# Attention weights w_v, w_q and w_k loaded behind the context loop, whole, instead of in halves behind its pairs 1 to 6

## The chip, the cores and the metric

The kernel runs on one core of a Trainium2 chip. The metric is the device time of one execution in microseconds, and the figure compared is the median of several executions. All tensors are float32 in device memory; the large matrix products over the context run on pairs of reduced-precision parts of the float32 values (a high and a low part), so that each of them takes three matmuls.

## The reference

The program is one layer of a perceiver with 256 query rows of width 512:

```python
x = x + cross_attention(layernorm(x), ctx)    # ctx: 25088 rows of 512; gated, two directions
x = x + self_attention(layernorm(x), Wq, Wk, Wv, Wo)   # 16 heads of 64
x = x + experts(layernorm(x))                 # 32 routed experts, top 1, and a shared one
return x

def self_attention(x, Wq, bq, Wk, bk, Wv, bv, Wo):
    q, k, v = x @ Wq + bq, x @ Wk + bk, x @ Wv + bv     # W: 512 x 1024
    scores = where(allowed, q @ k.T / sqrt(64), -inf)
    return softmax(scores) @ v @ Wo
```

The weights that the change moves are Wv, Wq and Wk of the self-attention, 512 x 1024 each (2048 KB). An expert has a gate, an up and a down matrix of 2048 KB each.

## The kernel before

**Three stages.** First comes the context loop: the 25088 context rows are taken in 49 blocks of 512, two blocks to a *pair*, pairs numbered 0 to 23 and a last single block. Then comes a tail with the gate of the cross-attention and the self-attention. Last come the experts, whose weights stream through eight places in the on-chip memory (`tile_at`), first beside the shared expert's work (experts 0 to 11) and then in a loop.

**One pair of the context loop.** `ctt` is a block of the context with its columns on the partitions, `nat` the same block with rows on the partitions, 1024 KB each. TensorE makes the scores of both blocks from `ctt` (`scores`, L558 to L560), then the products of the *pair before* with `nat` (`pair_product`, L571 to L573), 96 matmuls in all for a pair. Between scores and products stand the exponentials on ScalarE (`pexp`), a 32x32 transpose on VectorE (`turned`), a trip through device memory that finishes the transpose (four stores `strips<-turned` and one load `pt<-strips`, 1024 KB each way, in the helper `spread`), and the split of `pt` in a high part (ScalarE, `pt_hi`, L1052) and a low part (VectorE, `pt_lo`, L1266). TensorE waits for `pt_lo` before it starts a product.

**The order of the transfers.** All transfers but the runtime's own are issued by SyncE (SP), in program order on one queue. A helper `pair(u)` issues those of a pair: `ctt` twice, `nat`, the four stores and the load of `spread`, and the second `nat`. Each waits for the semaphore that says that its buffer is free, and what stands behind a waiting issue waits too. `spread` itself waits for the stores to land before it issues the load of `pt` (L355). Pairs 1 to 6 are written out one by one, each with half a weight matrix behind it (L391); pairs 7 to 22 are a hardware loop (`Fori`, L393); pair 23 is written out.

**Behind the loop.** After the last scores SP issues `w_vs` and `w_gate1` (L397, L398, 1024 KB each), then waits for the last products (`end_products`) and issues expert 0's three matrices (L409) and the shared expert's (L417 to L421). Those go to other places of the memory than `w_v`, `w_q` and `w_k`, which lie in a part that the loop doesn't use after pair 0. TensorE waits once, ahead of the values (`values`, L757), for all six halves (`watt_loaded`, 96), then runs the values of the first rows, the queries (L531 and L778, with `w_q`), and the keys (`keys`, L763, with `w_k`).

Of the kernel before, what the change touches and what calls it, by code (L numbers as in the profile page):

```python
# [18 lines left out]
HC = D // P  # L19
# [3 lines left out]
NS = NB // 2  # L23
# [6 lines left out]
DA = NH * DK  # L30
# [40 lines left out]
def perceiver_layer(nc, a):  # L71
    with ExitStack() as ctx:
# [5 lines left out]
        def at(name, shape, dt, offset):  # L78
            return nc.alloc_sbuf_tensor_at(name, shape, dt, offset=offset)
# [129 lines left out]
        w_q = at("w_q", [P, HC, DA], F32, RINGB + 2 * 3 * WB)  # L209
        w_k = at("w_k", [P, HC, DA], F32, RINGB + (2 * 3 + 1) * WB)  # L210
        w_v = at("w_v", [P, HC, DA], F32, RINGB + (2 * 3 + 2) * WB)
# [20 lines left out]

        names = """
        x_loaded0 x_loaded1 cols_loaded rows_loaded wqc_loaded wks_loaded wkc_loaded wqs_loaded wvc_loaded sel_loaded
        wg2_loaded wg1_loaded wvs_loaded nat_loaded0 nat_loaded1 ctt_loaded0 ctt_loaded1 end_nat_loaded strips_stored pt_loaded watt_loaded wo_loaded
        gsh_loaded ush_loaded dsh_loaded
        tile_loaded0 tile_loaded1 tile_loaded2 tile_loaded3 tile_loaded4 tile_loaded5 tile_loaded6 tile_loaded7
        wr_loaded out_stored
# [18 lines left out]
        s = {n: ctx.enter_context(nc.semaphore(n)) for n in names}  # L257
# [56 lines left out]
        def chunks(w, n=P):  # L314
            return w.rearrange("(c p) n -> p c n", p=n)

        def runs(w):

            return w.rearrange("(p c) n -> p (c n)", c=HC)

        def flat(t):
            return t[:, :, :].rearrange("p c n -> p (c n)")
# [7 lines left out]
        def _(sp):  # L330
# [8 lines left out]
            def load_columns(b, par):  # L339
                sp.dma_start(ctt[par][:, :, :], chunks(a["ctx_t"])[:, :, bass.ds(b * BLK, BLK)]).then_inc(ctt_loaded[par], 16)  # L340

            def load_rows(b, dst, sem):
                sp.dma_start(dst[:, :, :], a["ctx_rows"][bass.ds(b * BLK, BLK), :].rearrange("(t p) d -> p t d", p=P)
                             ).then_inc(sem, 16)

            def spread(u):


                sp.wait_ge(s["turned_ready"], u * 2 + 2)
                for g in range(G):  # L350
                    sp.dma_start(strips.rearrange("(k j) g n -> j k g n", k=G)[:, :, g, :],  # L351
                                 turned[g * Q:(g + 1) * Q, :, :, :, :].rearrange("j k h w i -> j k (h w i)")
                                 ).then_inc(s["strips_stored"], 16)
                sp.wait_ge(s["strips_stored"], u * (16 * G) + 16 * G)
                sp.dma_start(pt[:, :, :, :, :].rearrange("p g h w i -> p (g h w i)"), strips.rearrange("p g n -> p (g n)")  # L355
                             ).then_inc(s["pt_loaded"], 16)

            def pair(u, last=False):

                sp.wait_ge(s["scores_ready"], u * 2 + 1)  # L360
                load_columns(u * 2 + 2, 0)
                sp.wait_ge(s["scores_ready"], u * 2 + 2)
                if last:
                    load_rows(NB - 1, end_nat, s["end_nat_loaded"])
                else:
                    load_columns(u * 2 + 3, 1)
                sp.wait_ge(s["products_done"], u * 2 - 1)
                load_rows(u * 2, nat[0], nat_loaded[0])
                spread(u)
                sp.wait_ge(s["products_done"], u * 2)  # L370
                load_rows(u * 2 + 1, nat[1], nat_loaded[1])
# [12 lines left out]
            sp.wait_ge(s["scores_ready"], 2)  # L384
            load_columns(3, 1)
            spread(0)
            half = HC // 2 * DA
            for u, dst, src, h in ((1, w_k, "w_k", 0), (2, w_k, "w_k", 1), (3, w_v, "w_v", 0), (4, w_v, "w_v", 1),
                                   (5, w_q, "w_q", 0), (6, w_q, "w_q", 1)):
                pair(u)  # L390
                sp.dma_start(flat(dst)[:, h * half:(h + 1) * half], runs(a[src])[:, h * half:(h + 1) * half]  # L391
                             ).then_inc(s["watt_loaded"], 16)
            with sp.Fori(7, NS - 1) as u:  # L393
                pair(u)
            pair(NS - 1, last=True)
            sp.wait_ge(s["scores_ready"], NB)
            sp.dma_start(w_vs[:, :, :], chunks(a["w_vs_t"])).then_inc(s["wvs_loaded"], 16)  # L397
            sp.dma_start(w_gate1[:, :, :], chunks(a["w_g_t"][0:D, :])).then_inc(s["wg1_loaded"], 16)  # L398


            def expert_weights(e):
# [103 lines left out]
        def _(pe):  # L505
# [14 lines left out]
            def transpose_tile(t, src, ready, sem):  # L520

                pe.wait_ge(ready, t + 1)
                for c in range(HC):
                    last = pe.transpose(ps[:, t, c * P:(c + 1) * P], every_fourth(src, t, c), ident[:, :])
                last.then_inc(sem, 1)

            def project_tile(t, out, w, act, outs, sem=None, every=1):

                for o in outs:
                    for c in range(HC):  # L530
                        last = mm(out[:, o, t * P:(t + 1) * P], w[:, c, o * P:(o + 1) * P], act[:, c, t * P:(t + 1) * P],  # L531
                                  start=(c == 0), stop=(c == HC - 1))
                    if sem is not None and o % every == every - 1:
                        last.then_inc(sem, 1)

            def by_chunk(k, n=HC):

                return ps[:, k:k + n // 2, :].rearrange("p b (h n) -> p (b h) n", n=NQ)
# [222 lines left out]
            def keys(o):  # L761
                for c in range(HC):
                    last = mm(ps[:, k_bank[o], (o % 2) * NQ:(o % 2 + 1) * NQ], w_k[:, c, o * P:(o + 1) * P], a_t[:, c, :],  # L763
                              start=(c == 0), stop=(c == HC - 1))
                last.then_inc(s["ka_in_psum"], 1)

            pe.wait_ge(s["at_ready"], 1)
            pe.wait_ge(s["watt_loaded"], 96)
            for n in range(2):
                values(0, n)  # L770
            transpose_tile(1, an, s["an_ready"], s["at_in_psum"])
            pe.wait_ge(s["z_ready"], 2)
            project_tile(0, by_chunk(2, AC), w_q, a_t, range(AC // 2))
            pe.wait_ge(s["at_ready"], 2)
            project_tile(1, by_chunk(2, AC), w_q, a_t, range(AC // 2), s["qa_in_psum"])
            for o in range(AC // 2, AC):
                for c in range(HC):
                    last = mm(by_chunk(2, AC)[:, o, :], w_q[:, c, o * P:(o + 1) * P], a_t[:, c, :],  # L778
                              start=(c == 0), stop=(c == HC - 1))
                last.then_inc(s["qa_in_psum"], 1)  # L780
            for o in range(4):
                keys(o)
            pe.wait_ge(s["qa_ready"], AC)
# [923 lines left out]
```

## Time and profile before

| | |
|---|---|
| median of three executions | 1167.31 us (1166.6 to 1172.64) |
| the profiled execution: its time | 1165.06 us |
| the profiled execution: its span | 1163.3 us |
| TensorE busy | 1038.4 us, 89% of the span |
| VectorE busy | 618.1 us, 53% |
| ScalarE busy | 372.8 us, 32% |
| moved by DMA | 381.48 MB, 328 GB/s over the span |

The span is the time from the first to the last instruction of the core. Busy times of engines overlap, so they are not parts of a sum. A time below such as 582.92 counts from the start of the span.

### The profile page before, as it was taken

The page shows a single profiled execution, that of the slowest core. Times are in us where ns is not written, and L with a number is a line of the kernel's source. Part 1 is how long each engine was busy: PE and PEld are TensorE (multiplying, and loading weights), DVE is VectorE, ACT ScalarE, POOL GpSimd, SP SyncE. Part 2 cuts the span into 40 slices and gives each one's busy share as a digit, 9 for nine tenths or more (in the row PEclk, how much of TensorE's full clock was granted, in tenths as well). Part 3 has the DMA queues.
Part 4 walks back from the last instruction along what each step waited for, and adds up shares of the span by engine and source line. Part 5 has one row for each costly group of instructions (what it writes and reads, how often), then busy time and mean ns, then how long its engine had stood idle before and what let it go on. Part 6 is the DMA issues. An engine that isn't in the chain of part 4 may idle for free.

```text
span 1163.3 us, 16777 instructions
## 1 busy us (share of the span) xinstructions
PE 1038.4 (89%) x6736; PEld 714.6 (61%) x6736; DVE 618.1 (53%) x977; ACT 372.8 (32%) x546; POOL 3.5 (0%) x20
## 2 busy tenths in 40 slices
PE   9999999999999999999999999999887666667666
PEld 8867878878888888888866756454432222222223
DVE  4457878878878878878854365222121111111112
ACT  2444456546546556546433252000000000000000
POOL 1000000000000000000000000000000000000000
PEclk9999999999999999999999999999997898997989
DMA  9548799887888887888859435999999999999997
GB/s 347 188 145 301 284 350 349 305 297 282 286 296 284 285 303 278 286 298 282 287 193 384 145 145 230 428 425 425 426 426 426 428 428 428 428 428 429 426 429 308
DMA packets 91122, 381.48 MB, mean 328 GB/s; under 512 B 5584, under 2 KB 6224, under 8 KB 74064
## 3 DMA queue, kind: packets, MB, share of 16 engines
q1 hardware_dynamic: 91088, 381.00, 84.1%
q8 instruction: 25, 0.41, 0.1%
q14 instruction: 9, 0.07, 0.0%
HBM read 355.29 MB, written 25.69 MB: 327 GB/s over the span
## 4 chain that ended last, share of the span: by engine, by line
DMA 47%; PE 27%; DVE 17%; SPq 4%; ACT 2%; issue 2%; DVEq 0%; ACTq 0%
DMA deep<-in_r_down 23%; DMA strips<-turned 11%; DMA pt<-strips 9%; DVE nat_lo L1261 4%; DVE turned L1288 4%; PE ps L984 4%; DVE pt_lo L1266 4%; SPq L351 3%; DMA wide<-in_r_up 3%; DVE st L1273 2%; ACT pt_hi L1052 2%; PE ps L544 2%; PE ps L970 2%; PE ps L964 1%; DMA nat<-in_ctx_rows 1%
## 5 line engine op out<-in xcount | busy, mean ns | idle before, releaser
L558 PE MATMUL ps<-ctt_hi,q_hi 128*128 128x512 f32 x392 | 153.7, 392 | 0.0
L560 PE MATMUL ps<-ctt_hi,q_lo 128*128 128x512 f32 x392 | 152.6, 389 | 0.0
L559 PE MATMUL ps<-ctt_lo,q_hi 128*128 128x512 f32 x392 | 152.5, 389 | 0.0
L571 PE MATMUL ps<-nat_hi,pt_hi 128*128 128x512 f32 x368 | 143.8, 391 | 3.9 <-DVE pt_lo L1266 3.9
L573 PE MATMUL ps<-nat_hi,pt_lo 128*128 128x512 f32 x368 | 143.3, 389 | 0.0
L572 PE MATMUL ps<-nat_lo,pt_hi 128*128 128x512 f32 x368 | 143.3, 389 | 0.0
L1205 ACT ACTIVATE sg<-ps 128x256 f32<-128x256 f32 x32 | 12.3, 384 | 388.0 <-PE ps L964 388.0
L1602 DVE TENSOR_TENSOR hh<-sg,ps 128x256 f32<-128x256 f32 x32 | 13.5, 421 | 227.7 <-PE ps L970 227.7
L984 PE MATMUL ps<-deep,hh_t 128*32 128x512 f32 x496 | 77.9, 756 | 54.9 <-DMA deep<-in_r_down 53.6
L1256 DVE TENSOR_TENSOR ctt_lo<-ctt,ctt_hi 128x2048 fp32r<-128x2048 f32 x49 | 111.0, 2289 | 18.6 <-ACT ctt_hi L1044 18.2
L1048 ACT ACTIVATE nat_hi<-nat 128x2048 fp32r<-128x2048 f32 x48 | 92.1, 1918 | 79.4 <-DMA nat<-in_ctx_rows 79.4
L1261 DVE TENSOR_TENSOR nat_lo<-nat,nat_hi 128x2048 fp32r<-128x2048 f32 x48 | 109.9, 2289 | 9.2 <-ACT nat_hi L1048 6.9
L970 PE MATMUL ps<-wide,xg 128*32 128x256 f32 x1024 | 67.3, 407 | 45.3 <-DMA wide<-in_r_up 45.3
L1044 ACT ACTIVATE ctt_hi<-ctt 128x2048 fp32r<-128x2048 f32 x49 | 92.9, 1922 | 30.0 <-DMA ctt<-in_ctx_t 30.0
L1052 ACT ACTIVATE pt_hi<-pt 128x1024 fp32r<-128x1024 f32 x48 | 48.2, 1052 | 135.2 <-DMA pt<-strips 135.2
L1266 DVE TENSOR_TENSOR pt_lo<-pt,pt_hi 128x1024 fp32r<-128x1024 f32 x48 | 56.6, 1222 | 56.0 <-ACT pt_hi L1052 56.0
L558 PEld LDWEIGHTS ps<-ctt_hi,q_hi 128*128 128x128 f32 x392 | 73.6, 188 | 15.6 <-issue 0.5
L559 PEld LDWEIGHTS ps<-ctt_lo,q_hi 128*128 128x128 f32 x392 | 73.6, 188 | 15.6 <-issue 0.5
L560 PEld LDWEIGHTS ps<-ctt_hi,q_lo 128*128 128x128 f32 x392 | 73.6, 188 | 15.3
L571 PEld LDWEIGHTS ps<-nat_hi,pt_hi 128*128 128x128 f32 x368 | 69.1, 188 | 20.6 <-issue 6.4
L970 PEld LDWEIGHTS ps<-wide,xg 128*32 128x32 f32 x1024 | 32.7, 115 | 76.8 <-DMA wide<-in_r_up 55.9
L573 PEld LDWEIGHTS ps<-nat_hi,pt_lo 128*128 128x128 f32 x368 | 69.1, 188 | 14.5
(281 smaller groups left out, 1257.4 us busy)
## 6 DMA issues: line engine op xcount, KB each, us to landing
wide<-in_r_gate SPq DMA_DIRECT2D x32, 2048.0 KB, 26.0
wide<-in_r_up SPq DMA_DIRECT2D x32, 2048.0 KB, 27.4
deep<-in_r_down SPq DMA_DIRECT2D x31, 2048.0 KB, 25.8
ctt<-in_ctx_t SPq DMA_DIRECT2D x49, 1024.0 KB, 7.9
nat<-in_ctx_rows SPq DMA_DIRECT2D x48, 1024.0 KB, 7.4
strips<-turned SPq DMA_DIRECT2D x96, 256.0 KB, 5.1
pt<-strips SPq DMA_DIRECT2D x24, 1024.0 KB, 4.8
w_gate<-in_w_g_t SPq DMA_DIRECT2D x2, 1024.0 KB, 13.6
```

Of the source, the lines that this page charges most:

```text
L558: mm(o, qh, ctt_hi[par][:, c, :], start=(c == 0), stop=False)
L559: mm(o, qh, ctt_lo[par][:, c, :], start=False, stop=False)
L560: last = mm(o, ql, ctt_hi[par][:, c, :], start=False, stop=(c == HC - 1))
L571: mm(o, p_hi[:, w, :], n_hi[:, t, :], start=(first and t == 0), stop=False)
L572: mm(o, p_hi[:, w, :], n_lo[:, t, :], start=False, stop=False)
L573: last = mm(o, p_lo[:, w, :], n_hi[:, t, :], start=False, stop=(final and t == KT - 1))
L970: last = mm(ps[j * SLOT:(j + 1) * SLOT, 1, 0:GW], xg[:, c, :], up_w[:, c, j * GW:(j + 1) * GW], start=(c == 0), stop=(c == HC - 1))
L984: last = mm(ps[j * SLOT:(j + 1) * SLOT, 3, :], hh_t[:, m, :], down_w[:, m, :], start=(m < JG), stop=(m >= IC - JG))
L1044: act.activation(ctt_hi[par][:, :, :], ctt[par][:, :, :], ACT.Copy).then_inc(s["ctt_hi_ready"], 1)
L1256: dve.tensor_tensor(ctt_lo[par][:, :, :], ctt[par][:, :, :], ctt_hi[par][:, :, :].bitcast(F32), ALU.subtract).then_inc(s["ctt_lo_ready"], 1)
L1261: dve.tensor_tensor(lo[:, :, :], src[:, :, :], hi[:, :, :].bitcast(F32), ALU.subtract).then_inc(s["nat_lo_ready"], 1)
L1266: dve.tensor_tensor(pt_lo[:, half, :, :].rearrange("p w (g i) -> p w g i", g=G), pt[:, :, half, :, :].rearrange("p g w i -> p w g i"), pt_ ...
```

## The change

The loads of `w_v`, `w_q` and `w_k` leave pairs 1 to 6. Those pairs join the hardware loop, which now covers pairs 1 to 22. The three matrices are loaded whole, behind `w_vs` and `w_gate1`, before SP waits for the last products. Each has a semaphore of its own, and TensorE waits for `w_v` ahead of the values, for `w_q` ahead of the queries and for `w_k` ahead of the keys.

```diff
-        ... strips_stored pt_loaded watt_loaded wo_loaded
+        ... strips_stored pt_loaded wv_loaded wq_loaded wk_loaded wo_loaded
             spread(0)
-            half = HC // 2 * DA
-            for u, dst, src, h in ((1, w_k, "w_k", 0), (2, w_k, "w_k", 1), (3, w_v, "w_v", 0), (4, w_v, "w_v", 1),
-                                   (5, w_q, "w_q", 0), (6, w_q, "w_q", 1)):
-                pair(u)
-                sp.dma_start(flat(dst)[:, h * half:(h + 1) * half], runs(a[src])[:, h * half:(h + 1) * half]
-                             ).then_inc(s["watt_loaded"], 16)
-            with sp.Fori(7, NS - 1) as u:
+            with sp.Fori(1, NS - 1) as u:
                 pair(u)
             pair(NS - 1, last=True)
             sp.wait_ge(s["scores_ready"], NB)
             sp.dma_start(w_vs[:, :, :], chunks(a["w_vs_t"])).then_inc(s["wvs_loaded"], 16)
             sp.dma_start(w_gate1[:, :, :], chunks(a["w_g_t"][0:D, :])).then_inc(s["wg1_loaded"], 16)
+            sp.dma_start(flat(w_v), runs(a["w_v"])).then_inc(s["wv_loaded"], 16)
+            sp.dma_start(flat(w_q), runs(a["w_q"])).then_inc(s["wq_loaded"], 16)
+            sp.dma_start(flat(w_k), runs(a["w_k"])).then_inc(s["wk_loaded"], 16)
...
             pe.wait_ge(s["at_ready"], 1)
-            pe.wait_ge(s["watt_loaded"], 96)
+            pe.wait_ge(s["wv_loaded"], 16)
             for n in range(2):
                 values(0, n)
             transpose_tile(1, an, s["an_ready"], s["at_in_psum"])
             pe.wait_ge(s["z_ready"], 2)
+            pe.wait_ge(s["wq_loaded"], 16)
             project_tile(0, by_chunk(2, AC), w_q, a_t, range(AC // 2))
...
+            pe.wait_ge(s["wk_loaded"], 16)
             for o in range(4):
                 keys(o)
```

SP's queue in the context loop, before: pair 1 and the start of pair 2 as they are written out, from the first `ctt` of pair 1 on.

```order
21 L340 DMA ctt_111<-in_ctx_t 128x4x512
22 L340 DMA ctt_112<-in_ctx_t 128x4x512
23 L343 DMA nat_117<-in_ctx_rows 128x4x512
24 L351 DMA strips<-turned 32x4x512 x4
25 L355 DMA pt<-strips 128x2048
26 L343 DMA nat_118<-in_ctx_rows 128x4x512
27 L391 DMA w_k<-in_w_k 128x2048
28 L340 DMA ctt_111<-in_ctx_t 128x4x512
```

The same place after the change: the body of the hardware loop, run for pairs 1 to 22 (ISA and REGISTER_ALU rows set up the loop and its addresses).

```order
24 L340 DMA ctt_111<-in_ctx_t 128x4x512
25 L340 ISA
26 L340 DMA ctt_112<-in_ctx_t 128x4x512
27 L367 REGISTER_ALU
28 L343 ISA
29 L343 DMA nat_117<-in_ctx_rows 128x4x512
30 L351 DMA strips<-turned 32x4x512 x4
31 L354 ISA
32 L355 DMA pt<-strips 128x2048
33 L343 ISA
34 L343 DMA nat_118<-in_ctx_rows 128x4x512
35 L387 REGISTER_ALU
```

Between the second `nat` of a pair and the first `ctt` of the next no weight stands any more.

SP's queue behind the loop, before: from the last `nat` of pair 23 to the attention's output weight.

```order
84 L343 DMA nat_118<-in_ctx_rows 128x4x512
85 L397 DMA w_vs<-in_w_vs_t 128x4x512
86 L398 DMA w_gate_150<-in_w_g_t 128x4x512
87 L409 DMA wide_158<-in_r_gate 128x4096
88 L409 DMA wide_159<-in_r_up 128x4096
89 L409 DMA deep_168<-in_r_down 128x4096
90 L417 DMA wd_shared<-in_s_down 128x8x512
```

The same place after the change.

```order
42 L343 DMA nat_118<-in_ctx_rows 128x4x512
43 L391 DMA w_vs<-in_w_vs_t 128x4x512
44 L392 DMA w_gate_150<-in_w_g_t 128x4x512
45 L393 DMA w_v<-in_w_v 128x4096
46 L394 DMA w_q<-in_w_q 128x4096
47 L395 DMA w_k<-in_w_k 128x4096
48 L406 DMA wide_158<-in_r_gate 128x4096
49 L406 DMA wide_159<-in_r_up 128x4096
```

Three rows of 2048 KB have come in between `w_gate1` and expert 0's first matrix.

TensorE's rows of the attention after the change, where it first uses the three matrices (`a_t` is the normalized input, transposed).

```order
402 L754 MATMUL ps<-w_v,a_t 128x512 [waits wv_loaded,at_ready]
403 L754 MATMUL ps<-w_v,a_t 128x512 x7
...
406 L528 MATMUL ps<-a_t,w_q 128x128 [waits wq_loaded,z_ready]
407 L528 MATMUL ps<-a_t,w_q 128x128 x15
408 L528 MATMUL ps<-a_t,w_q 128x128 [waits at_ready]
409 L528 MATMUL ps<-a_t,w_q 128x128 x15
410 L776 MATMUL ps<-a_t,w_q 128x256 x16
411 L760 MATMUL ps<-a_t,w_k 128x256 [waits wk_loaded]
```

The matmuls and their order are those of before; the first one that uses each matrix carries a wait for it, where before the first of them all waited for `watt_loaded`.

## Rows read from the trace of the kernel before

**Rows 1.** The page's line of moved data: GB/s in 40 slices of 29.1 us.

```profile
GB/s 347 188 145 301 284 350 349 305 297 282 286 296 284 285 303 278 286 298 282 287 193 384 145 145 230 428 425 425 426 426 426 428 428 428 428 428 429 426 429 308
```

**Rows 2.** The chain of waits in order of time: start us, us, what.

```profile
823.05 34.17 DMA wide<-in_r_up
```

**Rows 3.** Busy time by stretch (count), granted clock, DMA share, GB/s: inside the loop.

```profile
240.00:560.00 320.00, 320.00 (x1412) 264.76 (x1412) 272.70 (x298) 183.58 (x223) 0.00 (x0) 1.00 0.82 288
```

**Rows 4.** What TensorE waited for, 85 to 300 us: total, times, longest.

```profile
PE ps L571 <- DVE pt_lo L1266: 3.9, 3, 1.9
```

**Rows 5.** SP's timeline (start us, us): first nat of pairs 1, 2, 9 and 23; last half.

```profile
87.81 0.37 SPq L343 DMA_DIRECT2D nat<-in_ctx_rows  x1
...
110.41 0.37 SPq L343 DMA_DIRECT2D nat<-in_ctx_rows  x1
...
209.67 0.50 SPq L391 DMA_DIRECT2D w_q<-in_w_q  x1
...
267.39 0.37 SPq L343 DMA_DIRECT2D nat<-in_ctx_rows  x1
...
572.04 0.37 SPq L343 DMA_DIRECT2D nat<-in_ctx_rows  x1
```

**Rows 6.** SP's timeline: the stores and the load of pairs 3, 7 and 12.

```profile
134.16 3.40 SPq L351 DMA_DIRECT2D strips<-turned  x4
143.33 0.34 SPq L355 DMA_DIRECT2D pt<-strips  x1
...
223.51 3.51 SPq L351 DMA_DIRECT2D strips<-turned  x4
...
232.47 0.34 SPq L355 DMA_DIRECT2D pt<-strips  x1
...
333.77 2.85 SPq L351 DMA_DIRECT2D strips<-turned  x4
341.22 0.34 SPq L355 DMA_DIRECT2D pt<-strips  x1
```

**Rows 7.** Busy time by stretch, 1 us each, columns as in rows 3.

```profile
133.00:134.00 1.00, 1.00 (x6) 0.84 (x5) 1.00 (x2) 1.00 (x1) 0.00 (x0) 1.00 1.13 406
...
267.00:268.00 1.00, 1.00 (x6) 0.81 (x6) 1.00 (x2) 1.00 (x2) 0.00 (x0) 1.00 0.16 61
```

**Rows 8.** SP's timeline behind the loop: last nat of pair 23, w_vs, expert 0.

```profile
580.61 0.43 SPq L343 DMA_DIRECT2D nat<-in_ctx_rows  x1
582.92 0.38 SPq L397 DMA_DIRECT2D w_vs<-in_w_vs_t  x1
...
605.56 0.35 SPq L409 DMA_DIRECT2D wide<-in_r_gate  x1
```

**Rows 9.** Busy time by stretch behind the loop, columns as in rows 3.

```profile
590.00:597.00 7.00, 7.00 (x37) 5.88 (x36) 6.47 (x9) 3.04 (x3) 0.00 (x0) 1.00 0.42 160
597.00:604.00 7.00, 7.00 (x35) 5.79 (x34) 3.50 (x5) 0.60 (x1) 0.00 (x0) 1.00 0.00 0
...
611.00:618.00 7.00, 7.00 (x20) 3.24 (x19) 1.57 (x3) 1.38 (x2) 0.00 (x0) 1.00 1.00 426
```

**Rows 10.** Timeline of TensorE: first matmuls with w_v, w_q, w_k and a shared weight.

```profile
625.11 7.03 PE L757 MATMUL ps<-w_v,a_t 128*128 128x512 f32 x16
...
632.44 7.31 PE L531 MATMUL ps<-a_t,w_q 128*128 128x128 f32 x64
...
646.50 10.52 PE L763 MATMUL ps<-a_t,w_k 128*128 128x256 f32 x48
...
712.85 1.56 PE L880 MATMUL ps<-y_t,wg_shared 128*128 128x256 f32 x6
```

**Rows 11.** Timeline at the loop's end: split of the last nat, and the last block.

```profile
588.41 1.91 ACT L1048 ACTIVATE nat_hi<-nat 128x2048 fp32r<-128x2048 f32 x1
...
594.77 1.22 DVE L1408 TENSOR_TENSOR end_pt_lo<-ps,end_pt_hi 128x1024 fp32r<-128x1024 f32 x1
...
596.72 0.39 PE L688 MATMUL ps<-end_nat_hi,end_pt_hi 128*128 128x512 f32 x1
```

More of the change, by code:

```diff
@@ L234, in perceiver_layer @@
         x_loaded0 x_loaded1 cols_loaded rows_loaded wqc_loaded wks_loaded wkc_loaded wqs_loaded wvc_loaded sel_loaded
-        wg2_loaded wg1_loaded wvs_loaded nat_loaded0 nat_loaded1 ctt_loaded0 ctt_loaded1 end_nat_loaded strips_stored pt_loaded watt_loaded wo_loaded
+        wg2_loaded wg1_loaded wvs_loaded nat_loaded0 nat_loaded1 ctt_loaded0 ctt_loaded1 end_nat_loaded strips_stored pt_loaded wv_loaded wq_loaded wk_loaded wo_loaded
         gsh_loaded ush_loaded dsh_loaded
```

## The prediction

> **What bounds the kernel now.** I first read where the time of the last stage comes from, since a gain early in the program counts only if it is still there at the end. From the 26th slice on DMA moves 425 to 429 GB/s without a break until the last slice [rows 1], and the chain of waits runs from 823 us on through the landing of expert weights [rows 2]. That stage starts when TensorE has left the attention and frees the first places of the expert weights, and from there its length is a number of bytes at a fixed rate. So the end comes as much earlier or later as TensorE reaches the experts. In the tail and in the context loop TensorE leads.
>
> Then the loop. Between 240 and 560 us TensorE is busy for 320.00 of 320 us, at the full granted clock, with DMA at a share of 0.82 and 288 GB/s [rows 3]. The reader is to see in this that a pair can't be shorter there. Its length is read from SP's issues of the first `nat` of each pair, which waits for the product before: 267.39 for pair 9 and 572.04 for pair 23 are 14 periods of 21.76 us [rows 5]. The early pairs are longer: from 110.41 (pair 2) to 267.39 (pair 9) 156.98 us pass in 7 periods, where 7 x 21.76 are 152.32. **The stretch in which the halves are loaded costs 4.7 us more than the same work costs later.** That is what this change could give back. The period ahead of it, 87.81 to 110.41, is 22.60 and so 0.84 too long as well [rows 5], but the stores that made it late were issued before any half; it isn't counted.
>
> What takes the time is shown in part by TensorE's waits: 3 times for `pt_lo`, 3.9 us in all, the longest 1.9 [rows 4]. `pt_lo` stands at the end of the trip through device memory. From the first store to the issue of `pt`, which waits for all four stores, pair 3 took 143.33 - 134.16 = 9.17 us and pair 7 232.47 - 223.51 = 8.96; pair 12, the slowest of pairs 8 to 23, took 341.22 - 333.77 = 7.45 [rows 6]. With the stores some 1.5 us late or more, TensorE waits: the two long waits are those of pairs 3 and 7. In the microsecond ahead of pair 3's stores DMA still moved 406 GB/s, ahead of pair 9's only 61 [rows 7]. A pair moves six times 1024 KB, or seven with a half; with seven the engines don't run dry before the stores come, and these queue behind older work. The last half was issued at 209.67, inside the queue that pair 7's stores met [rows 5].
>
> **The change part by part.**
>
> Removed from pairs 1 to 6: six issues, 1024 KB each. Pairs 2 to 8 then have the traffic of pairs 9 to 23. The two long waits go: of the 3.9 us of waits [rows 4] pair 1's may hold the 0.84 of its own period, so the two make at least 3.1 of the 4.7. The other 1.6 are the matmuls' restart behind each wait and small delays in periods without a wait, both of the same cause; I take two thirds of them, since I can't see each. Lower end 0 (the stores stay late), upper end 4.7, taken value 3.1 + 1.1 = 4.2 us.
>
> Pairs 1 to 6 in the hardware loop: SP has address rows more per pair. The 14 periods of rows 5 ran with them and TensorE never idle, so their price is 0, hidden by the same slack. From below nothing is won by it either.
>
> Added behind the loop: 6144 KB, 6.29 million bytes. SP issued `w_vs` at 582.92 and had nothing to issue until 605.56 [rows 8]. In the stretch from 590 to 597 DMA was down to a share of 0.42, and from 597 to 604 it moved nothing [rows 9]. `w_gate1` must have landed at about 590 + 0.42 x 7 = 593 us. From there the three matrices come at 426 GB/s, the rate of 611 to 618 [rows 9]: 4.9 us each, so `w_v` at about 598, `w_q` 603, `w_k` 608. TensorE first needs them at 625.1, 632.4 and 646.5 [rows 10]: 27, 29 and 38 us of room. Price 0. The cover is the tail's own work; were it gone, each matrix would cost its 4.9 us. At 160 GB/s, the low mean of 590 to 597, they would take 39 us and `w_k` would land at 632, still ahead of 646.5, but `w_v` at 606 and `w_q` at 619 too. So even this bound is 0.
>
> The Trainium skill, page DMA: Bandwidth & Descriptors, section Bandwidth, speaks against such packing: it says that device memory gives one core about 358 GB/s. By it the three would take 17.6 us in place of 14.8 (an estimate from that page). The trace's 426 GB/s are above it, and by either the price is 0.
>
> Moved past: expert 0's three matrices and the shared `wd`, issued at 605.56 [rows 8], now stand behind some 2.5 us of `w_k`. The shared gate's first matmul is at 712.85 [rows 10], and what SP issues after 646 finds an empty queue as before, so nothing of the expert stage's start moves by it. The two new waits of TensorE find their semaphores full; what is queued behind them is the attention, and it loses nothing.
>
> **Sum.** 4.2 us off the profiled execution's 1165.06 gives 1160.9. The median of the runs, 1167.31, is 2.25 us above that execution; the same off it gives 1163.1 us, 0.36% faster. What a measurement here can tell from no change is about 0.5%, 5.8 us, so I forecast **no difference that can be told**, a little on the fast side.
>
> **The rivals.**
>
> *The stores stay late* (no gain). Pairs 4, 5 and 6 had halves too and no wait, and pair 7 is the first of the hardware loop: its lateness might be the loop's start, which now falls on pair 1, or chance. For it: not each half brought a wait. Against it: 16 later pairs, none late, and pair 3 was written out. If only the longest wait goes, the gain is about 1.9 us [rows 4], 1165.4; if none, 1167.3.
>
> *All comes back and more.* With the queue emptier, the wait of pair 1's stores (0.84 us) may shrink, or the executions whose median is compared may have had more late stores than the profiled one, being 2.25 us longer. Then up to 4.7 + 2.3 = 7 us, 1160.3.
>
> *The last `nat` comes late* (slower). It is issued at 580.61 [rows 8], was being split at 588.41, and the chain behind it (its low part, that of the last block, then `end_pt_lo` from 594.77 to 595.99) ends 0.7 us before TensorE starts the last block at 596.72 [rows 11]. If the engines served the transfers in parallel and not in order, the three new ones would take bandwidth from it. Shared evenly among six, what it lacks at 585 (some 0.7 of its million bytes) needs 4.2 million bytes at about 410 GB/s, 10 us: landed at 595, 6.6 us late, 5.9 us lost, net 1.7 slower, 1169.0. Served last of all it would land near 604 and cost 15, 1178. It decides from a landing 0.7 + 4.2 = 4.9 us late, about 593.3. Against it: `w_vs` and `w_gate1` were behind it already and `nat` was there in under 8 us.
> The Trainium skill, same page, section Queues, rings and completion order, says that each DMA engine takes one queue's descriptors in ring order, with nothing ordering the 16 engines among each other. By that rule this rival falls, and the trace agrees so far.
>
> *`w_v` late*: 27 us of room; would need 8 MB to take twice the time. Under 1 in 50.
>
> **How the numbers follow.** Gain of 3 to 5 us: 0.60. Less gain, the first rival: 0.22. More than 5 us: 0.11, two thirds of it over 5.8. Slower by the last `nat` or another wait in the tail: 0.07, half of it over 0.5%. Hence faster 0.08, same 0.88, slower 0.04. The range: the first two cases give 1162.3 to 1167.3; executions differ by about a microsecond at the median, which takes it to 1160.8 to 1168.0.
>
> **What would show it.** In the profile after, the period from the first `nat` of pair 2 to that of pair 9 is 152.5 to 153.5 us in place of 156.98, and the stores of pairs 3 and 7 take under 7.6 us. TensorE's waits for `pt_lo` before 300 us fall from three to one, that of pair 1. DMA is busy from 593 to about 608 less the gain, and TensorE has no wait on `w_v`, `w_q` or `w_k`. The expert stage keeps its length. I am wrong if the waits for `pt_lo` are still there in pairs without a half, if TensorE idles ahead of the last block, or if the loop gives back its 4 us and the end doesn't.

## The result

The changed kernel takes 1162.68 us (median of 9 executions, 1160.61 to 1165.29), the kernel before beside it 1167.81 (1164.0 to 1172.64): the medians are 5.1 us apart. The ratio is 0.9952, 95% interval 0.9934 to 0.997, which is 5.6 us with an interval from 3.5 to 7.7. In a later comparison on another occasion (told below) the ratio was 0.9974, interval 0.9959 to 0.9989, and the medians were 2.6 us apart. The two intervals overlap between 0.9959 and 0.997. The forecast was 1163.1 us.

The profiled execution of the changed kernel spans 1160.0 us, that of before 1163.3. SP's timeline shows where the first 4.6 of the difference come from: the first `nat` of pairs 1, 2, 9 and 23, to be read beside [rows 5].

```profile
87.05 0.37 SPq L343 DMA_DIRECT2D nat<-in_ctx_rows  x1
...
109.90 0.37 SPq L343 DMA_DIRECT2D nat<-in_ctx_rows  x1
...
262.31 0.37 SPq L343 DMA_DIRECT2D nat<-in_ctx_rows  x1
...
567.07 0.37 SPq L343 DMA_DIRECT2D nat<-in_ctx_rows  x1
```

From pair 2 to pair 9 pass 262.31 - 109.90 = 152.41 us, where it was 156.98. The period ahead of them is 22.85 (22.60 before), and the 14 behind take 304.76 (304.65 before). TensorE's waits between 85 and 300 us, to be read beside [rows 4], and the one behind the loop:

```profile
PE ps L568 <- DVE pt_lo L1265: 0.8, 1, 0.8
...
PE ps L685 <- DVE pt_lo L1265: 1.6, 1, 1.6
```

Of the three waits for `pt_lo` the one of pair 1 is left. The stores of pairs 3 and 7, on the timeline, beside [rows 6]:

```profile
133.20 2.00 SPq L351 DMA_DIRECT2D strips<-turned  x4
140.05 0.34 SPq L355 DMA_DIRECT2D pt<-strips  x1
...
220.28 3.18 SPq L351 DMA_DIRECT2D strips<-turned  x4
227.28 0.34 SPq L355 DMA_DIRECT2D pt<-strips  x1
```

They take 6.85 and 7.00 us, where they took 9.17 and 8.96. In the microsecond ahead of pair 3's stores DMA moves 66 GB/s where it moved 406 [rows 7]; the same view shows the two stretches behind the loop, full now where DMA idled before [rows 9]:

```profile
132.00:133.00 1.00, 1.00 (x6) 0.81 (x5) 1.00 (x2) 1.00 (x1) 0.00 (x0) 1.00 0.18 66
590.00:597.00 7.00, 7.00 (x33) 5.79 (x32) 5.03 (x11) 0.00 (x0) 0.00 (x0) 1.00 1.03 440
597.00:604.00 7.00, 7.00 (x28) 4.56 (x27) 1.49 (x2) 0.60 (x1) 0.00 (x0) 1.00 0.94 386
```

The view of DMA issues gives the landing of the three matrices (last column, us from issue to landing), and the timelines their issues and TensorE's first use [rows 8, 10]:

```profile
w_v<-in_w_v SPq DMA_DIRECT2D x1, 2048.0 KB, 14.8
w_q<-in_w_q SPq DMA_DIRECT2D x1, 2048.0 KB, 19.1
w_k<-in_w_k SPq DMA_DIRECT2D x1, 2048.0 KB, 22.1
```

```profile
578.94 0.57 SPq L393 DMA_DIRECT2D w_v<-in_w_v  x1
579.55 1.84 SPq L394 DMA_DIRECT2D w_q<-in_w_q  x1
581.43 0.60 SPq L395 DMA_DIRECT2D w_k<-in_w_k  x1
```

```profile
620.52 7.03 PE L754 MATMUL ps<-w_v,a_t 128*128 128x512 f32 x16
```

`w_v` lands at 578.94 + 14.8 = 593.7, `w_q` at 598.7, `w_k` at 603.5; the values start at 620.52 with no wait.

Added up over the profiled executions: the start-up was 0.8 us shorter, pair 1's period 0.3 longer, the seven periods 4.6 shorter, the rest of the loop 0.1 longer, the tail from pair 23 to the issue of expert 2's first matrix (703.45 before, 698.86 after) 0.4 longer, and the expert stage from there 1.3 longer (461.1 where it was 459.9). The sum is the 3.3 us between the spans. The last item is not of the change: the same stretch took 460.7 to 461.3 in six other kernels of this study, three of which load the weights in the loop, 460.8 in a second profile of the kernel before and 460.0 in a second one of the changed kernel.

### The profile page after: what moved, and what is told of

Read it like the earlier page. It is cut to its first block, busy times and chain, and to the rows that moved or that the text cites. A ratio compares the mean times of both kernels' runs of the same rounds, so it can differ in the third digit from the quotient of the medians.

```text
span 1160.0 us, 16853 instructions
## 1 busy us (share of the span) xinstructions
PE 1033.0 (89%) x6736; PEld 713.5 (62%) x6736; DVE 617.7 (53%) x977; ACT 372.1 (32%) x546; POOL 3.5 (0%) x20
## 4 chain that ended last, share of the span: by engine, by line
DMA 47%; PE 27%; DVE 18%; SPq 3%; ACT 2%; issue 2%; DVEq 0%; ACTq 0%
DMA wide<-in_r_up 26%; DMA strips<-turned 11%; DMA pt<-strips 10%; DVE nat_lo L1260 4%; DVE pt_lo L1265 4%; DVE turned L1287 4%; PE ps L969 3%; SPq L351 3%; DVE st L1272 2%; ACT pt_hi L1051 2%; PE ps L541 2%; PE ps L963 1%; PE ps L997 1%; PE ps L983 1%; PE ps L528 1%
## 5 line engine op out<-in xcount | busy, mean ns | idle before, releaser
L983 PE MATMUL ps<-deep,hh_t 128*32 128x512 f32 x496 | 74.7, 728 | 55.7 <-DMA deep<-in_r_down 55.7
```

## The experiments

Each shows its edit to the kernel before or to the changed kernel. The yardstick is the time from pair 2's first `nat` to pair 9's, the "seven periods"; without any delay it is 152.3 us.

### The two kernels once more

No edit: a second profile of each, and a third of the changed kernel with a second timing.

> The kernel before once more, for a second profile. My theory: halves leave the stores of some pairs late, and which of them shifts from execution to execution; pair 2 to pair 9 again takes 154 to 158 us in place of 152.3, with waits for pt_lo, not necessarily behind pairs 3 and 7. If the two long waits of the first profile were chance, the seven periods take 152.3 to 153 here.

> The changed kernel once more, for a second profile: pair 2 to pair 9 takes 152.3 to 153 us again, with no wait for pt_lo of over 1 us behind pair 2.

> The changed kernel against the kernel before, in more rounds. The two profiles of the kernel before lose 4.7 and 2.2 us in the stretch with the halves, those of the changed kernel 0.2 and 0.4. My theory (the loop alone gives the gain, and it varies with the execution): a ratio of 0.996 to 0.9985, 2 to 4.5 us. If the first comparison's 5.1 us were the typical gain, something beyond those seven periods would have to be gained.

The kernel before, 1164.26 us in this one execution; its first `nat` of pairs 2 and 9 and TensorE's waits from 85 to 300 us:

```profile
110.00 0.37 SPq L343 DMA_DIRECT2D nat<-in_ctx_rows  x1
...
264.49 0.37 SPq L343 DMA_DIRECT2D nat<-in_ctx_rows  x1
```

```profile
PE ps L571 <- DVE pt_lo L1266: 1.6, 3, 0.9
```

The seven periods take 154.49 us, 2.2 too long, where the first profile lost 4.7. There is no wait of 1.4 or 1.9 us any more, but three small ones; behind pair 1 the longest stores (8.11 us) are again pair 3's, pair 5's take 7.72, and the 2.1 us of lateness are spread over pairs 3, 5, 6 and 7. So the loss is there each time and its size and its places are of the execution. The changed kernel lost 0.4 us in its second profile (152.69) and 0.4 in its third (152.76). The spans of single executions alone wouldn't show the gain: 1163.3 and 1162.5 us before, 1160.0, 1161.0 and 1162.5 after. Timed over 12 executions against 17 of the kernel before it took 1163.34 us to 1165.98, the ratio of 0.9974 named above. In the first comparison the kernel before was the one that was slower (1167.81, where four later comparisons have medians of 1166.0 to 1166.6); the changed one differs by 0.7 us between the two. So the gain is nearer to 3 us than to 5.

### Where the halves stand

```diff
-            for u, dst, src, h in ((1, w_k, "w_k", 0), (2, w_k, "w_k", 1), (3, w_v, "w_v", 0), (4, w_v, "w_v", 1),
-                                   (5, w_q, "w_q", 0), (6, w_q, "w_q", 1)):
+            with sp.Fori(1, 10) as u:
+                pair(u)
+            for u, dst, src, h in ((10, w_k, "w_k", 0), (11, w_k, "w_k", 1), (12, w_v, "w_v", 0), (13, w_v, "w_v", 1),
+                                   (14, w_q, "w_q", 0), (15, w_q, "w_q", 1)):
...
-            with sp.Fori(7, NS - 1) as u:
+            with sp.Fori(16, NS - 1) as u:
```

> The kernel before with the six halves behind pairs 10 to 15 in place of 1 to 6. My theory (a half more in a pair keeps the DMA engines busy until the stores of the next pair come, and these land late): the period from pair 2's first nat to pair 9's falls from 156.98 to about 152.5 us, and the lateness moves with the halves: the seven periods from pair 11 to pair 18 take 154.5 to 158 us in place of 152.3, with one to three waits of TensorE for pt_lo there. Time within 1.5 us of the kernel before. Rival (the start of the hardware loop or the kernel's start-up makes pairs 3 and 7 late): pairs 11 to 18 stay at 152.3, time 3 to 4 us under the kernel before.

1165.6 us, ratio to the kernel before 1.0005 (0.9979 to 1.0031). Pair 2 to pair 9 now takes 152.37 us, so what pairs 3 and 7 lost went with the halves. From pair 11 to pair 18 it is 153.68 us, 1.4 too long (152.3 to 152.9 in the ten profiles with the loop's usual order and no weight there): less than the 154.5 named, with one wait for `pt_lo` of 0.5 us and two periods of 22.07 and 22.50. The longest stores there are pair 13's, 7.70 us. The place of the loss is shown, and that neither the start-up nor the hardware loop makes it. With the halves still in the loop the median gains nothing. The size was expected too large, from the one profile at hand.

### Pairs written out, without halves

```diff
-            with sp.Fori(1, NS - 1) as u:
+            for u in range(1, 7):
+                pair(u)
+            with sp.Fori(7, NS - 1) as u:
                 pair(u)
```

> The changed kernel, with pairs 1 to 6 written out again but no half behind them. My theory: writing out costs and saves nothing; pair 2 to pair 9 takes 152.3 to 152.8 us, time within 1 us of the changed kernel. Rival (the first trip of the hardware loop makes pair 7's stores late): TensorE waits 1 to 2 us for pt_lo behind pair 7 as before, and half of the gain is gone.

1163.5 us, 0.9978 (0.996 to 0.9997) of the kernel before; seven periods 152.65; no wait for `pt_lo` behind pair 7, nor behind any other pair. Writing the pairs out shows no effect either way.

### The same bytes in larger and in smaller lumps

```diff
-                pair(u)
-                sp.dma_start(flat(dst)[:, h * half:(h + 1) * half], runs(a[src])[:, h * half:(h + 1) * half]
-                             ).then_inc(s["watt_loaded"], 16)
+                pair(u)
+                if u % 2:
+                    dst, src = ((w_k, "w_k"), (w_v, "w_v"), (w_q, "w_q"))[u // 2]
+                    sp.dma_start(flat(dst), runs(a[src])).then_inc(s["watt_loaded"], 16)
```

> The kernel before with whole matrices of 2048 KB behind pairs 1, 3 and 5 and none behind 2, 4 and 6: the same bytes in lumps of twice the size. My theory: the queue is 5 us of transfer longer where the engines have some 2 us to spare, so the stores of pairs 2, 4 and 6 are 2 to 3 us late; pair 2 to pair 9 takes 158 to 162 us, three waits for pt_lo of 1.5 to 3 us, time 1 to 4 us over the kernel before. Rival (a late store is chance and not a matter of bytes in the queue): the same 157 us as before, and waits at places that have nothing to do with the lumps.

1168.74 us, 1.003 (1.0015 to 1.0045). The seven periods take 158.23 us, and the stores of pairs 2, 4 and 6 take 8.94, 8.70 and 8.82 us; those of pairs 3, 5 and 7 take 6.8 to 7.1. Pair 2's on the timeline:

```profile
114.48 1.76 SPq L351 DMA_DIRECT2D strips<-turned  x4
123.42 0.34 SPq L355 DMA_DIRECT2D pt<-strips  x1
```

The pattern and the sum are those expected (158.23, at the lower end of the range), the waits are not. From 85 to 300 us TensorE waits for this:

```profile
PE ps L558 <- ACT ctt_hi L1044: 3.3, 2, 1.9
PE ps L558 <- DVE ctt_lo L1256: 1.0, 1, 1.0
PE ps L571 <- DVE pt_lo L1266: 0.4, 1, 0.4
```

The lump delays the two `ctt` that are issued right behind it, ScalarE gets to their high part late, and TensorE waits in the scores, ahead of the place where it would have waited for `pt_lo`.

Quarters of 512 KB behind pairs 1 to 12:

```diff
+            for u in range(1, 13):
+                pair(u)
+                dst, src = ((w_k, "w_k"), (w_v, "w_v"), (w_q, "w_q"))[(u - 1) // 4]
+                h = (u - 1) % 4
+                sp.dma_start(flat(dst)[:, h * DA:(h + 1) * DA], runs(a[src])[:, h * DA:(h + 1) * DA]
+                             ).then_inc(s["watt_loaded"], 16)
```

> The kernel before with quarters of 512 KB behind pairs 1 to 12: the same bytes, spread. My theory: a quarter takes 1.2 us of transfer, less than what the engines stand idle for in a pair, so the stores come on time; pair 2 to pair 9 takes 152.3 to 153.5 us and the time is within 1 us of the changed kernel. Rival (any weight in the loop's queue disturbs, through the issues and not the bytes): the waits remain, 2 or more of over 1 us among pairs 2 to 13.

1163.39 us, 0.9981 (0.9967 to 0.9994); seven periods 152.32, with a quarter behind each of these pairs. Behind pair 12 the stores once took 7.91 us and two periods 22.0 on the mean; stores of up to 7.8 us occur in pairs without a weight too. So 512 KB a pair cost next to nothing, 1024 KB cost 1.4 to 4.7 us over six pairs, and 2048 KB every other pair 5.9.

The same four kernels side by side, in the microsecond from the issue of a pair's first `nat` on, before its own bytes move much: the changed kernel (pair 3), quarters (pair 3), the kernel before (pairs 3 and 5), whole matrices (pair 2). The last number is GB/s.

```profile
131.69:132.69 1.00, 1.00 (x6) 0.83 (x5) 1.00 (x2) 1.00 (x1) 0.00 (x0) 1.00 0.13 51
...
133.27:134.27 1.00, 1.00 (x6) 0.81 (x5) 1.00 (x2) 1.00 (x1) 0.00 (x0) 1.00 0.08 29
...
132.43:133.43 1.00, 1.00 (x6) 0.81 (x5) 1.00 (x2) 1.00 (x3) 0.00 (x0) 1.00 1.06 414
...
178.26:179.26 1.00, 1.00 (x6) 0.81 (x6) 1.00 (x2) 1.00 (x3) 0.00 (x0) 1.00 1.07 418
...
112.73:113.73 1.00, 1.00 (x6) 0.81 (x5) 1.00 (x2) 0.15 (x2) 0.00 (x0) 1.00 1.02 399
```

Without a weight or with a quarter DMA has nearly run dry by then; with a half or a whole matrix it hasn't. But the half ahead of pair 5 left DMA as busy as the one ahead of pair 3, and pair 5's stores took 6.90 us where pair 3's took 9.17. So a queue that hasn't drained goes with all stores that took over 8 us behind a weight, and not every such queue makes the stores late; what picks the pair isn't shown.

### The room behind the loop

The three loads behind expert 0's matrices and the shared down matrix:

```diff
             sp.dma_start(wd_shared[:, :, :], chunks(a["s_down"])).then_inc(s["dsh_loaded"], 16)
+            sp.dma_start(flat(w_v), runs(a["w_v"])).then_inc(s["wv_loaded"], 16)
+            sp.dma_start(flat(w_q), runs(a["w_q"])).then_inc(s["wq_loaded"], 16)
+            sp.dma_start(flat(w_k), runs(a["w_k"])).then_inc(s["wk_loaded"], 16)
```

> The changed kernel with the three loads behind expert 0's matrices and the shared down matrix. These 8 MB are issued at about 601 us. In order and at 426 GB/s they take until about 621, then w_v lands at about 626, w_q at 631 and w_k at 636. TensorE wanted them at about 620, 628 and 642 in the changed kernel. My theory (the queue is served in order, each load has its place): TensorE waits 5 to 6 us for w_v, which gives w_q and w_k their time, and the kernel is 5 to 6 us slower than the changed one, about 1168. Rival (the engines serve the transfers side by side): all seven end together at about 636, TensorE waits up to 16 us for w_v, time about 1178.

1174.54 us, 1.0076 (1.0054 to 1.0098): between the two numbers named, some 6 us above my theory's. SP's timeline and TensorE's:

```profile
603.32 11.73 SPq L412 DMA_DIRECT2D w_v<-in_w_v  x1
615.09 2.11 SPq L413 DMA_DIRECT2D w_q<-in_w_q  x1
617.24 0.57 SPq L414 DMA_DIRECT2D w_k<-in_w_k  x1
```

```profile
630.41 9.68 PE L754 MATMUL ps<-w_v,a_t 128*128 128x512 f32 x16 [9.37 <-DMA w_v<-in_w_v]
```

Adding the landing times (27.0, 20.1 and 22.8 us from the issue), `w_v` was there at 630.3, `w_q` at 635.2 and `w_k` at 640.0: one after the other, 4.9 us apart, as a queue served in order gives at 426 GB/s, and not all together. But the first is 4 us later than I had it. From 602 to 630 us, in steps of 2 us, the same view as above adds up to 11.3 million bytes, a mean of 403 GB/s where I had taken 426; that is 1.5 us. And the five transfers are only 10.5 million: some engines were already in the next one while another was still in `w_v`, which is another 2 us. That part is argued from the sums, not seen engine by engine.

The rest of the time lost is the clock. The stretches of 10, 4 and 6 us around the wait (granted clock third from the end):

```profile
620.00:630.00 10.00, 1.04 (x3) 0.19 (x1) 4.19 (x10) 3.46 (x4) 0.00 (x0) 0.77 1.05 423
630.00:634.00 4.00, 3.59 (x5) 1.55 (x6) 0.00 (x0) 0.00 (x0) 0.00 (x0) 0.50 1.01 430
634.00:640.00 6.00, 6.00 (x14) 2.61 (x13) 0.69 (x1) 0.00 (x0) 0.00 (x0) 0.87 1.01 429
```

After an idle 9.4 us TensorE ran at half its clock (1.2 GHz) before it came back to 2.4, and the 16 matmuls took 9.68 us in place of 7.03. A wait of 9.4 us cost 12.

The three loads ahead of the last `nat`, the rival that was to make the kernel slower:

```diff
                 sp.wait_ge(s["products_done"], u * 2)
+                if last:
+                    sp.dma_start(flat(w_v), runs(a["w_v"])).then_inc(s["wv_loaded"], 16)
+                    sp.dma_start(flat(w_q), runs(a["w_q"])).then_inc(s["wq_loaded"], 16)
+                    sp.dma_start(flat(w_k), runs(a["w_k"])).then_inc(s["wk_loaded"], 16)
                 load_rows(u * 2 + 1, nat[1], nat_loaded[1])
```

> The changed kernel with the three loads just ahead of the last nat of pair 23, which was the slower rival's price. In order that nat lands 14.8 us later than in the changed kernel, and with 0.7 us of room TensorE waits about 14 us behind the first of the last blocks; w_vs and w_gate1 land late by as much but are needed after it. Time 13 to 15 us over the changed kernel, about 1176 to 1178. If transfers were served side by side, nat would land only some 9 to 10 us late and the time would be about 1171.

1179.64 us, 1.0105 (1.006 to 1.0149). ScalarE's timeline and TensorE's:

```profile
600.83 1.91 ACT L1048 ACTIVATE nat_hi<-nat 128x2048 fp32r<-128x2048 f32 x1 [15.28 <-DMA nat<-in_ctx_rows]
```

```profile
605.17 0.77 PE L686 MATMUL ps<-nat_hi,pt_hi 128*128 128x512 f32 x1 [13.97 <-ACT end_nat_hi L1125]
```

The wait is the 14 us that order gives, and not the 9 to 10 of transfers served side by side. The view names `end_nat_hi` as its releaser; what was late is `nat`, 15.28 us, for which ScalarE waited with `end_nat_hi` queued behind it. From there to the end of the products the kernel took some 2.7 us more than the changed one, again with the granted clock at 0.50 from 605 to 609 us. That clock was not in my sum, and so the time is 16 to 17 us over the changed kernel's two medians where 13 to 15 were expected.

The three loads ahead of `w_vs` and `w_gate1`:

```diff
+            sp.dma_start(flat(w_v), runs(a["w_v"])).then_inc(s["wv_loaded"], 16)
+            sp.dma_start(flat(w_q), runs(a["w_q"])).then_inc(s["wq_loaded"], 16)
+            sp.dma_start(flat(w_k), runs(a["w_k"])).then_inc(s["wk_loaded"], 16)
             sp.dma_start(w_vs[:, :, :], chunks(a["w_vs_t"])).then_inc(s["wvs_loaded"], 16)
...
-            sp.dma_start(flat(w_v), runs(a["w_v"])).then_inc(s["wv_loaded"], 16)
-            sp.dma_start(flat(w_q), runs(a["w_q"])).then_inc(s["wq_loaded"], 16)
-            sp.dma_start(flat(w_k), runs(a["w_k"])).then_inc(s["wk_loaded"], 16)
```

> The changed kernel with the three loads ahead of w_vs and w_gate1 and not behind them. In order, w_vs lands 14.8 us later than in the changed kernel, at about 601 us where it lay at 586, and up to 2 us more if the engines are out of step; TensorE wants it at 600.8. So a wait of 0.5 to 3 us for w_vs and none for w_gate1 (3 us later, wanted at 609), time 0 to 3 us over the changed kernel. If the price is 0 the place behind w_vs was free to choose; over 5 us would speak against a queue served in order.

1165.93 us, 0.9991 (0.9976 to 1.0006), 2.6 to 3.3 over the changed kernel's two medians. TensorE's wait:

```profile
PE ps L710 <- DMA w_vs<-in_w_vs_t: 0.9, 1, 0.9
```

Against the kernel before measured beside each, the distance is 2.0 and 4.5 us. So the wait is there as expected and the order behind the loop is not free, but it explains 0.9 of some 3 us. In the profiled execution pair 1's first `nat` was 3.5 us later than in the changed kernel's (90.50 to 87.05), 1.9 of it a wait for the weight `w_qc` in the first 10 us, and the expert stage was 1.3 us longer (462.4 to 461.1); the first lies ahead of anything that the edit touches. How much of the difference of the medians is such scatter stays open.

### The stores ahead of nat

If what stands ahead of the stores makes them late, the 1024 KB of `nat` can be taken from there:

```diff
-                sp.wait_ge(s["products_done"], u * 2 - 1)
-                load_rows(u * 2, nat[0], nat_loaded[0])
-                spread(u)
+                def first_rows():
+                    sp.wait_ge(s["products_done"], u * 2 - 1)
+                    load_rows(u * 2, nat[0], nat_loaded[0])
+
+                spread(u, first_rows)     # called between the stores and the wait for them
```

> The kernel before, halves in place, with the stores of each pair issued ahead of its first nat and not behind it. My theory (what makes the stores late is what stands in the queue ahead of them): 1024 KB less stand there, 2.4 us, so pairs 3 and 7 come on time; pair 2 to pair 9 takes 152.3 to 153.5 us with the halves still there, time 3 to 5 us under the kernel before. The new risk is nat itself, which now lands about 2 us later and which ScalarE splits ahead of pt. Rival (a half costs its 2.4 us wherever it stands): 155 us or more.

> The changed kernel with the stores of each pair issued ahead of its first nat. The loop has only the wait of pair 1 (0.8 us) and the one behind pair 23 (1.6 us) left to give. My theory: pt comes 1.5 to 2.5 us earlier, both waits go, 1.5 to 2.5 us under the changed kernel, about 1160.5. Rival (nat, now behind the stores, is late for ScalarE, which splits it ahead of pt): no gain, or a wait for nat_lo of about 1 us in every pair and 10 us or more lost.

Both were wrong by far: 1236.81 us with the halves (1.0593, 1.0547 to 1.064) and 1235.19 without (1.0585, 1.0549 to 1.0622). What I had named as the risk of the first and as the rival of the second, a `nat` late for ScalarE, is what came, and a pair pays three times the price named. The waits of the second between 300 and 560 us, and ScalarE there:

```profile
ACT nat_hi L1052 <- DMA nat<-in_ctx_rows: 97.4, 21, 9.6
DVE nat_lo L1265 <- ACT nat_hi L1052: 66.9, 11, 7.0
...
PE ps L573 <- DVE pt_lo L1270: 25.6, 11, 3.7
```

```profile
320.91 1.92 ACT L1052 ACTIVATE nat_hi<-nat 128x2048 fp32r<-128x2048 f32 x1 [8.35 <-DMA nat<-in_ctx_rows]
323.40 2.01 ACT L1056 ACTIVATE pt_hi<-pt 128x1024 fp32r<-128x1024 f32 x2 [0.57 <-DMA pt<-strips]
```

The stores of pair 1 took 7.3 us where they had taken 9.2: there `nat` had been issued 0.4 us ahead of them. Those of the other pairs took 6.8 to 7.5 us as before: `nat`, issued 1.2 to 1.6 us ahead in the changed kernel, had not held them up visibly. And `nat` now lands only some 2.5 us ahead of `pt` (ScalarE's waits end at 320.91 and 323.40). ScalarE splits it first, VectorE makes its low part (2.29 us) and a maximum (1.22 us) before `pt_lo`, and so TensorE waits 2.3 us a pair on the mean. A pair takes about 25.0 us in place of 21.76; the other 0.9 us is for the most part TensorE's clock, which falls behind the longer of these waits (see the last section).

With pairs that long the kernel with the halves tests my theory no more. In the microsecond ahead of its pair 3's stores, issued at 138.10, DMA had run dry although a half had stood in the queue:

```profile
137.00:138.00 1.00, 1.00 (x7) 0.81 (x6) 1.00 (x1) 1.00 (x1) 0.00 (x0) 1.00 0.00 0
```

That the halves hardly matter there (1236.8 to 1235.2) says that a slower loop hides them, and nothing of what 1024 KB less ahead of the stores are worth at 21.76 us a pair. The two show by how little the loop holds: the order that the changed kernel has puts `nat` into the microseconds in which the transposed blocks aren't ready yet.

No version beat the changed kernel; the one with quarters left in the loop (1163.39 us) can't be told from it.

## Why the prediction was right

**The expert stage starts as much earlier as TensorE gets there.** Right. The issue of expert 2's first matrix came 4.6 us earlier, and the stage behind it has a length of 459.9 to 462.4 us in all fourteen profiles, with times from 1161.7 to 1237.6. Its own scatter of up to 2.5 us is as large as much of what is measured here.

**4.7 us lost in seven periods, of which the change gives back 4.2.** Right for the two executions first profiled: 156.98 to 152.41. The term was read from one execution, though. A second one of the same kernel lost 2.2 us there; the measured 5.1 and 2.6 us stand on both sides of 4.2. That the forecast of 1163.1 us came within half a microsecond is in part luck: the 1167.31 from which it starts is about 1 us above what the kernel before measured four times later (1166.0 to 1166.6), and 4.2 is about as much above a typical gain, so the two cancel. That `pt_lo` was late behind pairs 3 and 7 was the place of that one execution.

**Why the stores are late.** The part that holds: it is the bytes of the half. The lost time moved with the halves, vanished without them, all but vanished with quarters, and doubled lumps made the stores of every pair behind a lump late. With lumps, though, TensorE's time went through the late `ctt` and not through `pt_lo`. What I drew from it in the experiments, that 1024 KB less ahead of the stores would bring them 2.4 us earlier, did not come out. In an ordinary pair without a half it brought nothing, only in pair 1, where `nat` stands right in front of them; behind a half it was not tested, since the loop had become slower. All this fits with what has not drained when the stores come being what counts, and not what was issued ahead of them; but in each profile only some of the six pairs behind a half had late stores, and why those is open.

**The hardware loop for pairs 1 to 6 costs nothing.** Right within the scatter, by the kernel with these pairs written out (1163.5 us).

**The three loads behind the loop cost nothing.** Right. `w_v`, `w_q` and `w_k` landed at 593.7, 598.7 and 603.5; the prediction had 598, 603 and 608 on the old time scale, which is 4.4 to 5.0 us later than the new one. The room was 27, 29 and 38 us. The 358 GB/s that the prediction weighed as a bound did not hold here: between 590 and 597 us DMA moved 440. The section of the Trainium skill that the prediction took it from (page DMA: Bandwidth & Descriptors, section Bandwidth) gives about 358 GB/s to each core when both cores of a pair stream, and 425 GB/s as measured for a core alone, and only the second fits this trace. The two kernels that took the room away lost 10 us and more; so the place matters, not only that the loop is over.

**Pair 1's wait.** It was left out of the sum and is still there: 0.8 us. In the trace before it was 0.59, so that the two long waits made 3.3 us and not only the 3.1 of the sum.

**The rivals.** The first (no gain, or that of one wait) is out as a rule, but an execution such as the second profile comes near it. The second, over 5 us, is what the first comparison measured by its median, with 4.2 inside its interval; nothing beyond the seven periods was found that would give it. The third, the late `nat`, did not occur; in the kernel that puts the loads ahead of it, they cost 14 us of wait where 15 were worked out for a `nat` served last. The Trainium skill, page DMA: Bandwidth & Descriptors, section Queues, rings and completion order, has each engine take one queue's work in order, and by its section Two DMAs through the same engine are not ordered nothing orders the engines among each other. The landings 4.9 us apart agree with the first; the some 2 us by which some engines seem to have run ahead of the last one in `w_v` fit the second, but are worked out from sums.

## What to carry to other kernels

Before moving a load out of a loop, compare periods of the loop with and without it on the same profile: here 4.7 us in seven periods, which the busy shares of the profile don't show. A load that is hidden on the average can still be late at one place of a period, and there its size counts: a quarter was all but free where a half was not. And one profile gives the size of such a loss only roughly, since how it falls on the pairs changes with the execution; a second profile of the kernel before would have said so ahead of the change.

## What the runs showed of the hardware

A wait that is long enough costs more than itself. After waits of 9.4 and 14 us TensorE's granted clock was 0.50 over the next 4 us, and 2.6 to 2.7 us more were lost each time; after the waits of 0.6 to 1.9 us in the loop the clock stayed at 1.00. The changed kernel with the stores ahead of `nat` shows the clock falling at shorter waits than 9.4 us. Between 300 and 600 us its waits alternate between 0.7 to 1.1 us and 3.2 to 3.7. Behind the one of 1.11 us (pair 10) the clock stayed at 1.00; behind those of 3.30 and 3.51 us it was about 0.50 for the next 3 us, here the first:

```profile
303.06 0.76 PE L573 MATMUL ps<-nat_hi,pt_hi 128*128 128x512 f32 x1 [3.30 <-DVE pt_lo L1270]
```

```profile
303.00:306.00 3.00, 2.94 (x7) 2.39 (x8) 2.86 (x8) 0.37 (x1) 0.00 (x0) 0.51 0.92 352
```

Half the clock for 3 us in every second pair is an estimated 0.75 us a pair, most of the 0.9 that its waits leave unexplained.

SP can be held by an issue itself. With expert 0's three matrices and the shared down matrix in the queue, the issue of `w_v` took 11.73 us where it took 0.57 in the changed kernel, and everything behind it on SP waited along. With the three loads ahead of the last `nat` it was `w_gate1`'s issue, 14.37 us.
